# A two-layer language tower: bias through TensorE in the last MLP, sums through TensorE in the recurrence, and an earlier seam between the two

**Profile.** The page is one execution under the profiler, slowest core; times in us unless marked ns, Lnnn a source line. Parts: engine busy times, 40 slices in busy tenths (PEclk is TensorE's granted clock), DMA queues, the critical chain, the costliest instruction groups (busy, mean ns, idle before and its releaser), DMA issues. The chain is left out here.

```text
span 1983.9 us, 36760 instructions
## 1 busy us (share of the span) xinstructions
PE 1755.9 (89%) x11491; PEld 1311.3 (66%) x11506; DVE 1345.0 (68%) x4599; ACT 1227.9 (62%) x3350; POOL 469.1 (24%) x738
## 2 busy tenths in 40 slices
PE   6999999999999999959999799999996756887665
PEld 4788888888888888736666466777673235775443
DVE  5566666666666666524322388888886986998996
ACT  3565555555665555512322399898986775774997
POOL 6222222221222222120000233433330002332122
PEclk9999999999999999979999999999998987998887
DMA  8200000000000000060000000000000000000000
GB/s 206 27 1 1 0 1 0 1 0 1 0 1 0 1 0 0 1 224 1 0 1 0 1 2 0 0 0 0 0 0 1 1 1 0 1 1 1 22 33 32
DMA packets 17211, 27.93 MB, mean 14 GB/s; under 512 B 3024, under 2 KB 13904, under 8 KB 16720
## 3 DMA queue, kind: packets, MB, share of 16 engines
q1 hardware_dynamic: 15568, 22.53, 3.3%
q0 software_dynamic: 1536, 4.20, 1.6%
HBM read 22.52 MB, written 4.19 MB: 13 GB/s over the span
## 5 line engine op out<-in xcount | busy, mean ns | idle before, releaser
L505 ACT ACTIVATE t_pr<-t_sm,t_nmx 128x256 f32<-128x256 f32 x512 | 253.2, 496 | 88.9 <-DVE t_nmx L366 88.9
L366 DVE CUSTOM_DVE_ANT_0 t_sm<-t_ring,t_mask 128x256 f32<-128x256 f32 x512 | 181.5, 420 | 149.7 <-issue 99.5
L258 PE MATMUL t_ring<-t_xT,t_wqk 128*128 128x256 f32 x1024 | 233.5, 381 | 0.7 <-ACT t_xT L522 0.7
L514 ACT ACTIVATE t_at<-t_ring,t_bv 128x256 f32<-128x256 f32 x128 | 53.7, 471 | 255.1 <-PE t_ring L303 255.1
L258 PEld LDWEIGHTS t_ring<-t_xT,t_wqk 128*128 128x128 f32 x1024 | 190.9, 191 | 24.8 <-ACT t_xT L522 1.1
L899 ACT ACTIVATE m_hid<-m_psH,m_bias 128x512 f32<-128x512 f32 x64 | 44.0, 687 | 176.6 <-PE m_psH L821 176.6
L383 DVE TENSOR_SCALAR t_pr<-t_pr,t_rsu 128x256 f32<-128x256 f32 x512 | 147.0, 351 | 4.5
L1579 ACT ACTIVATE r_pr<-r_sm,r_nmx 128x256 f32<-128x256 f32 x256 | 130.4, 509 | 14.3 <-DVE r_nmx L1453 14.3
L821 PE MATMUL m_psH<-m_xT,m_w 128*128 128x512 f32 x256 | 123.6, 607 | 8.4 <-ACT m_xT L891 8.4
L528 ACT ACTIVATE t_pT<-t_ring 128x512 f32<-128x512 f32 x256 | 129.3, 581 | 0.0
L278 PE MATMUL t_ring<-t_qk 64*128 64x256 f32 x1024 | 128.1, 389 | 0.8 <-DVE t_qk L375 0.8
(11 more groups left out here) (290 smaller groups left out, 4021.4 us busy)
## 6 DMA issues: line engine op xcount, KB each, us to landing
out_dram<-b_res SPq DMA_DIRECT2D x16, 256.0 KB, 2.1
m_w<-in_mlp_W_dram SPq DMA_DIRECT2D x2, 1024.0 KB, 6.3
m_braw<-in_ter_w_dram SPq DMA_DIRECT2D x2, 1024.0 KB, 14.0
t_tokb<-in_tok_x_dram SPq DMA_DIRECT2D x1, 1920.0 KB
t_wqk<-in_tok_Wq_dram SPq DMA_DIRECT2D x4, 256.0 KB, 4.4
t_wqk<-in_tok_Wk_dram SPq DMA_DIRECT2D x4, 256.0 KB, 5.3
t_wv<-in_tok_Wv_dram SPq DMA_DIRECT2D x4, 256.0 KB, 6.3
t_wo<-in_tok_Wo_dram SPq DMA_DIRECT2D x1, 1024.0 KB
```

Source lines behind the costliest of these rows:

```text
L258: m = pe.matmul(out[:, j * T:(j + 1) * T], wqk[:, u, j, k, i * P:(i + 1) * P], xT[:, k, :], start=(k == 0), stop=(k == KB - 1))
L366: m = dve.tensor_tensor_reduce(sm[:, i, j, :], ps_in[:, t * T:(t + 1) * T], mask[:, par, t, :], -1.0, UNSET, ALU.add, ALU.min, nmx[:, i, j ...
L505: m = nc.scalar.activation(pr[:, par, i, j, :], sm[:, i, j, :], ACT.Exp, bias=nmx[:, i, j:j + 1], scale=-1.0, accum_out=su[:, i, j:j + 1])
```

**Timings so far.**

| what | before |
|---|---|
| device time, median of 3 | 1988.08 us |
| profiled execution, its own time | 1985.8 us |
| its span in the trace | 1983.9 us |
| busy over the span: TensorE, VectorE, ScalarE, GpSimd | 1755.9, 1345.0, 1227.9, 469.1 us |
| recurrence turn in the middle, from start to start of the kv product | 10.0 us |
| ternary turn, from start to start of the final sum | 8.73 us |
| last operation of the last recurrence turn on VectorE, first of the steady ternary turns | about 1831, about 1842 us |
| ScalarE, gelu of 1024 elements; scaled copy of 1024 elements | 1.05, 1.23 us |
| TensorE, the 256 transposes of the hidden rows | 18.1 us |

**Task.**

```python
# recurrence, per sequence b: mix with the token before, three projections, a decaying scan, norm, output projection
y = (norm(r * (first * kv + scan(decay, kv))) @ Wo)      # kv = k * v
H = H + y                                                # the sum that the change moves

# ternary MLP, per sequence u
def bitlinear(x, w, b):
    xn = rmsnorm(x)
    xq = activation_quant(xn)        # integers of -128..127, divided by a scale of the row
    wq = weight_quant(w)             # -1, 0, 1 by one scale of the matrix
    return xq @ wq.T + b
h = gelu(bitlinear(layernorm(H), w1, b1))    # 256 -> 1024
out = H + bitlinear(h, w2, b2)               # 1024 -> 256
```

**Modification.**

- Recurrence: the sum `H + y` is no longer a VectorE operation. TensorE multiplies H by the identity into the same PSUM tile ahead of the output projection, and ScalarE copies the sum back to H (`summed`). The tile of centred rows is doubled and its limits are taken a turn later.
- Ternary MLP: `biased` is gone. With the bias written as three bf16 parts and the reciprocal of each row's scale as three more, one more matmul per 512 columns adds bias / scale to the integers in PSUM; ScalarE's gelu reads PSUM and applies the row's scale itself. The parts of the bias are made once in the first MLP (`ternary_bias`), those of the reciprocals in two parts (`split_scales`), and one more transpose per sequence carries them into `xT`.
- The scaled copy of the hidden rows (`h_scaled`, ScalarE) becomes a VectorE operation in `h_integers`; one of the two rows operations of `quantise` goes from VectorE to ScalarE (`scaled_rows`).
- The order of stages changes on TensorE, ScalarE and VectorE; `up` waits for each half of its PSUM by itself.
- The scales' parts are split at sequence 10, no longer 12; the ternary turns start two recurrence turns earlier, and the recurrence runs one turn longer.

```diff
+                def ternary_bias():      # in the first MLP, group 7 of 8, ahead of residual(7)
+                    c = Chain(dve, b_chain, 0, 0)
+                    for half in range(2):
+                        dve.tensor_reduce(pick[:, half, :], ident[:, half * 64:half * 64 + 9].rearrange("p (i j) -> p j i", j=3),
+                                          AX.X, ALU.add)
+                    c.link(dve.tensor_scalar(b1s[:, 0, :], b1[:, :], 1.0, None, ALU.mult))
+                    dve.tensor_tensor(pick[:, 0, :], pick[:, 0, :], pick[:, 1, :], ALU.add)
+                    for part in range(2):
+                        c.link(dve.tensor_tensor(b1[:, :], b1[:, :], b1s[:, part, :], ALU.subtract))
+                        c.link(dve.tensor_scalar(b1s[:, part + 1, :], b1[:, :], 1.0, None, ALU.mult))
+                    c.link(dve.tensor_scalar(k["b1"][:, :], b1s[:, 0, :], pick[:, 0, 0:1], None, ALU.mult))
+                    for part in range(1, 3):
+                        c.link(dve.scalar_tensor_tensor(k["b1"][:, :], b1s[:, part, :], pick[:, 0, part:part + 1], k["b1"][:, :],
+                                                        ALU.mult, ALU.add))
...
 # recurrence, TensorE: out_proj
+                pe.matmul(psY[:, t, :], ident[:, :], H[:, b * NT + t, :], start=True, stop=False)
                 for kb in range(KB):
                     m = pe.matmul(psY[:, t, :], oT[:, kb, t * P:(t + 1) * P], wo[:, kb, :],
-                                  start=(kb == 0), stop=(kb == KB - 1))
+                                  start=False, stop=(kb == KB - 1))
 # recurrence, ScalarE
+        def summed(b):
+            act.wait_ge(y_done, b + 1)
+            nc.scalar.activation(H[:, b * NT:(b + 1) * NT, :], psY[:, :, :], ACT.Copy).then_inc(res, 1)
         def turn(b):
             staged(key_evac, b + 1)
+            staged(summed, b - 2)
             staged(affine, b - 1)
 # recurrence, VectorE
-        def residual(b):
-            dve.wait_ge(y_done, b + 1)
-            dve.tensor_tensor(H[:, b * NT:(b + 1) * NT, :], psY[:, :, :], H[:, b * NT:(b + 1) * NT, :], ALU.add
-                              ).then_inc(res, 1)
-            staged(residual, b - 2)
-            staged(peaks, b - 3)
+            staged(peaks, b - 4)
 # ternary MLP
-    PARTS = ((0, 3 * U // 4), (3 * U // 4, U))
+    PARTS = ((0, 10), (10, U))
+    def split_scales(eng, part):     # part 0 on VectorE, part 1 on GpSimd in ternary turn 3
+        c = slice(PARTS[part][0] * NT, PARTS[part][1] * NT)
+        chain = Chain(eng, s_chain, part, 5)
+        eng.wait_ge(inv_ready, part + 1)
+        for i in range(3):
+            chain.link(eng.tensor_scalar(parts[:, i, c], inv[:, c], 1.0, None, ALU.mult))
+            if i < 2:
+                chain.link(eng.tensor_tensor(inv[:, c], inv[:, c], parts[:, i, c], ALU.subtract))
+        chain.close()
+        eng.wait_ge(consts, 2)
+        for i in range(3):
+            x = parts[:, i, c]
+            three = bass.AP(tensor=x.tensor, offset=x.offset, ap=list(x.ap) + [[0, 3]])
+            m = eng.tensor_scalar(split[:, c, 3 * i:3 * i + 3], three, 1.0, None, ALU.mult)
+        m.then_inc(split_ready, 1)
 # TensorE: x_transposes
+            pe.wait_ge(split_ready, 1 if u < PARTS[0][1] else 2)
+            pe.transpose(psX[:, KB * T:KB * T + P], split[:, u * NT:(u + 1) * NT, :].rearrange("p t s -> p (t s)"), identb[:, :]
+                         ).then_inc(xt_done, 1)
 # TensorE: up
-            need(pe, y_ready, u)
             for t in range(NT):
+                need(pe, h_ready, (u - 1) * NT + t + 1)
+                rows = slice(t * (P // NT), (t + 1) * (P // NT))
                 for c in range(F // 512):
+                    out = psH[:, t, c * 512:(c + 1) * 512]
                     for kb in range(KB):
...
+                    m = pe.matmul(out, xT[rows, KB * T:KB * T + P], b1[rows, c * 512:(c + 1) * 512], start=False, stop=True)
+                m.then_inc(up_done, 1)
         def turn(u):
             staged(down, u - 1)
-            staged(x_transposes, u + 3)
             staged(up, u + 2)
             staged(h_transposes, u)
+            staged(x_transposes, u + 3)
 # ScalarE
-            nc.scalar.activation(xT[:, :, :], psX[:, :, 0:T], ACT.Copy).then_inc(xt_ready, 1)
+            nc.scalar.activation(xT[:, :], psX[:, 0:KB * T + P], ACT.Copy).then_inc(xt_ready, 1)
+        def scaled_rows(u):
+            act.wait_ge(scales_ready, 1 if u < PARTS[0][1] else 2)
+            need(act, xi_ready, u)
+            c = u * NT
+            nc.scalar.activation(xf[:, 0, :], H[:, c, :], ACT.Identity, bias=nmf[:, c:c + 1], scale=fac[:, c:c + 1]
+                                 ).then_inc(xf_act, 1)
         def gelu(u):
-            act.wait_ge(y_ready, u + 1)
             need(act, h_used, u - 1)
             for t in range(NT):
-                m = nc.scalar.activation(h[:, u % 2, t, :], y[:, t, :], ACT.Gelu)
-            m.then_inc(h_ready, 1)
+                c = u * NT + t
+                act.wait_ge(up_done, c + 1)
+                nc.scalar.activation(h[:, u % 2, t, :], psH[:, t, :], ACT.Gelu, scale=deq[:, c:c + 1]).then_inc(h_ready, 1)
-        def h_scaled(u):
-            act.wait_ge(fac2_ready, u + 1)
-            need(act, hi_ready, u)
-            for t in range(NT):
-                m = nc.scalar.activation(hf[:, t, :], h[:, u % 2, t, :], ACT.Identity, bias=magic[:, :],
-                                         scale=fac2[:, t:t + 1])
-            m.then_inc(h_used, 1)
         def turn(u):
+            staged(ht_evac, u - 1)
             staged(xt_evac, u + 2)
-            staged(ht_evac, u - 1)
             staged(gelu, u + 1)
-            staged(h_scaled, u)
+            staged(scaled_rows, u + 3)
             staged(squares, u + 1)
 # VectorE
-        def biased(u):
-            dve.wait_ge(up_done, u + 1)
-            need(dve, h_ready, u)
-            for t in range(NT):
-                c = u * NT + t
-                m = dve.scalar_tensor_tensor(y[:, t, :], psH[:, t, :], deq[:, c:c + 1], b1[:, :], ALU.mult, ALU.add)
-            m.then_inc(y_ready, 1)
         def h_integers(u):
+            dve.wait_ge(fac2_ready, u + 1)
+            need(dve, hi_ready, u)
+            for t in range(NT):
+                m = dve.tensor_scalar(hf[:, t, :], h[:, u % 2, t, :], fac2[:, t:t + 1], MAGIC, ALU.mult, ALU.add)
+            m.then_inc(h_used, 1)
...
         def turn(u):
-            staged(biased, u + 1)
             staged(h_scales, u)
+            staged(h_integers, u)
             staged(quantise, u + 3)
             staged(h_limits, u + 1)
-            staged(h_integers, u)
             staged(finish, u - 1)
 # the order of turns
-        AHEAD, BEHIND, LEAD = 4, 3, 4
+        AHEAD, BEHIND, SEAM = 4, 4, B - 2
...
-                if b >= B + BEHIND - LEAD:
-                    think(b - B - 2)
-            for u in range(1, B + 1):
+                if b >= SEAM:
+                    think(b - SEAM - 3)
+            for u in range(B + BEHIND - SEAM - 3, B + 1):
                 think(u)
```

More of the change, by code:

```diff
@@ L664, in kept_tensors @@
         w1=sb("w1", [P, KB, F], BF16), w2=sb("w2", [P, FJ, D], BF16), wmean=sb("wmean", [P, 2]),
-        b1=sb("b1", [P, F]), b2=sb("b2", [P, D]))
+        b1=sb("b1", [P, F], BF16), b2=sb("b2", [P, D]))
 def rotary_tensors(nc, ctx):
@@ L695, in token_mlp @@
         wsum = sb("wsum", [P, 2], F32)
+        b1 = sb("b1", [P, F], F32)
+        b1s = sb("b1s", [P, 3, F], BF16)
+        pick = sb("pick", [P, 2, 3], F32)
         wall = sb("wall", [P, 2], F32)
@@ L723, in token_mlp @@
         q_chain, w_quant, w_turned, w_ready, identb_ready = (s_(n) for n in ("q_chain", "w_quant", "w_turned", "w_ready", "identb_ready"))
-        t_chain, w_summed, w_all = (s_(n) for n in ("t_chain", "w_summed", "w_all"))
+        t_chain, w_summed, w_all, b_chain = (s_(n) for n in ("t_chain", "w_summed", "w_all", "b_chain"))
         bias_ready, rb_ready, bo_done, bo_ready = (s_(n) for n in ("bias_ready", "rb_ready", "bo_done", "bo_ready"))
@@ L745, in token_mlp @@
                       (k["lw"][:, :, :, :], ahead["rec_wkvr"]), (k["lwo"][:, :, :], ahead["rec_wo"]),
-                      (k["b1"][:, :], row(ahead["ter_b1"])), (k["b2"][:, :], row(ahead["ter_b2"]))]
+                      (b1[:, :], row(ahead["ter_b1"])), (k["b2"][:, :], row(ahead["ter_b2"]))]
         LOADED, QNT, ROT = 16 * len(loads), 16 * len(qnt_loads), 16 * len(rot_loads)
@@ L1062, in group @@
                         ternary_weights()
+                    if g == 7:
+                        ternary_bias()
                     residual(g)
@@ L1925, in recurrence @@
     st3 = sb("st3", [P, NT, 6], F32)
-    xc = sb("xc", [P, NT, D], F32)
+    xc = sb("xc", [P, 2, NT, D], F32)
     psX, psK, psV, psR = (banks["early"][:, i, :].rearrange("p (k t) -> p k t", k=KB) for i in range(4))
@@ L2082, in affine @@
             m.then_inc(ob_ready, 1)
+        def summed(b):
+            act.wait_ge(y_done, b + 1)
```

(96 more changed lines are left out.)

**After the run.** The kernel needs nearly the same time, 0.32% more.

The changed kernel takes 1993.18 us (median of 10 runs, 1990.69 to 1994.86), the kernel before, run beside it, 1986.58 us: a ratio of 1.0032, 95% interval 1.0023 to 1.0042. It is slower by 0.3%.

What follows compares the result with a forecast made beforehand. Each stage was bound by its busiest engine: VectorE in the recurrence, ScalarE and VectorE in the ternary stretch, then a ScalarE-TensorE loop. Recurrence 6 + ternary turns 15 + seam 10 = 31 us, 1988 to 1957 us, range 1943 to 1974.

Steps and rivals of the forecast that it cites:

- Engines' work: Ternary turn: VectorE falls from 8.4 to about 7.1 us, new 1024-element operations 0.7 each; ScalarE falls to about 7.0.
- The loop of ScalarE and TensorE: Ternary turn: hT copy, xT copy, first gelu, twelve matmuls, sixteen transposes and hand-overs take 7.6 to 8.5 us; 7.6 taken.
- the 15 us of the forecast: Ternary stretch: a turn falls from 8.73 to 7.6 us, over fourteen turns 15 us less.
- The recurrence: Recurrence turn of 10 us, paced by VectorE: the 0.68 us sum leaves, 0.6 us a turn over ten turns, 6 us less.
- The seam: Recurrence into ternary turns: starting two turns earlier saves one turn of all, less fuller shared turns and scales; net about 10 us.
- The sum: Whole kernel: 6 + 15 + 10 = 31 us less, 1988 to 1957 us.
- The way to the other side that the prediction named: Ternary loop: TensorE's waits drop it to half clock, turn about 11 us, ending near 2001 us; slower given 0.03.
- the other two terms: Recurrence, 6 us less, and the seam into the ternary turns, about 10 us less.

**Why the prediction was wrong.**

The forecast was 1957 us, 31 us less; the changed kernel takes 1993.18 us, 0.3% more than before. A ternary turn is the time from one final sum on GpSimd (the input row plus the MLP's result) to the next.

**The main cause.** The two bias operations that the change took from VectorE (2.47 us a turn) were also the cover of a loop through GpSimd. VectorE's last stage of a ternary turn releases GpSimd's final sum (1.27 us); the inverse root of the hidden rows' squares stands behind that sum in GpSimd's order (with hand-overs 2.5 us for both); and VectorE's first stage of the next turn needs the root. Without the bias in front, VectorE stands still for 2.51 us in every turn, and the turn is 9.87 us, where it was 8.73. With GpSimd's two stages exchanged and nothing else, the changed kernel takes 1974.62 us, 0.58% less than the kernel before, at 8.37 us a turn. With VectorE's last stage put ahead of its limits, so that 2.2 us of its own work cover the gap again, it takes 1971.44 us, at 8.21 us a turn. With 1.04 us more on GpSimd between sum and root, the turn grows by 1.00 us. And the kernel before, with all its work kept and only the hidden scales put ahead of the bias, goes from 8.73 to 12.12 us a turn and to 2031.18 us, in a single run. The exchange on GpSimd alone leaves the kernel before as it was, at a ratio of 0.9994.

**The step that failed.** The prediction took the new turn from each engine's work and from one loop of ScalarE and TensorE, 7.6 us. It counted the bias only as work to be removed, and gave GpSimd, which is busy for 13 of 50 us there, no place in the sum. The runs showed the loop through GpSimd in its place, 7.36 us of VectorE's work and a wait of 2.51. The chain that ended last in the kernel before had it: it alternated between GpSimd's final sum and root in every turn, with VectorE's turn between them put down as "issue".

```profile
1911.58 1.27 POOL b_res L2254
...
1913.21 0.71 POOL b_rs L2262
1913.92 6.36 issue
```

There bias and root ended 0.03 us apart, at 1913.89 and 1913.92.

**Engines' work: right.** VectorE was put at 7.1 us a turn and has 7.36 without its wait; the new operations at 0.7 each and take 0.75. ScalarE was put at 7.0 and has 7.1 (56.69 us busy in 79, at 9.87 a turn).

**The loop of ScalarE and TensorE: mis-sized.** It was summed as hT copy (ScalarE's copy of the transposed hidden rows), xT copy (that of the transposed input rows), first gelu, up and transposes: 7.6 to 8.5 us. 7.6 was chosen, with each of the twelve products of up at 0.21 us, because a fuller TensorE should keep its clock. Once the GpSimd wait is covered, TensorE does keep it (granted clock 1.00 from 1900 to 1912 us), and the loop is 8.21 us all the same: hT copy 1.93, down 1.76, up 3.41, transposes 1.11. The term that was too small is up, 3.41 us for 2.5. In the kernel before, at a granted clock of 1.00, the eight products of up, each over 128 rows, take 1.89 us, at most 0.24 each.

```profile
1916.29 1.89 PE L2289 MATMUL lb_early<-k_w,b_xT 128*128 128x512 bf16 x8
```

The four bias products, each over 64 rows only, add at least 1.5 us to that, 0.38 each: more than a product over 128 rows. The sum also had xT copy and first gelu where the loop runs through down, which stands ahead of up in TensorE's order and waits for the hT copy; that slip cost next to nothing, as the two were put at 1.8 us and down takes 1.76. With the transposes ahead of up, which takes up out of the loop, the turn fell to 7.7 to 7.8 us. So in the order of the change the ternary turns could not give the 15 us of the forecast: with the cover restored the stretch from the first to the last final sum is 121.0 us, 7.8 less than before. The change as made has 140.83, 12.04 more than the 128.79 of before.

**The recurrence: right.** Its turn fell from 10.0 to 9.44 us, and from the third to the fourteenth sequence it took 103.8 us for 108.9: 5 of the 6 us forecast. The room that TensorE was said to have is used up: it is busy for 49.56 of 50 us there, where it had been for 42.50.

**The seam: wrong.** Some 10 us were forecast from the earlier start. The first final sum, recurrence and seam together, comes 3.7 us earlier, not 16. Of what is missing, 2.8 us lie within what differs from run to run. The first product of key and value starts 1.1 us later than in the profiled run before (1663.01 us for 1661.91), and TensorE's third key product takes 3.47 us for 1.99, at a granted clock of 0.55 from 1673.7 to 1677.1 us, which puts the next product of key and value back by 1.7 us. Two variants of the kernel before, which differ from it only by an exchange of two stages in the last MLP, have that long product too (3.07 us with GpSimd's stages exchanged, 3.06 with the hidden scales ahead of the bias) and start at 1661.42 and 1660.34 us; the changed kernel's variants, alike up to there, start anywhere from 1660.65 to 1663.25.

The rest lies at the end of the recurrence. Its last two turns, with 3.6 us of scales, their parts and the first rows among them, take 18.55 us for 15.80, so that the last sequence's product of key and value starts at 1807.05 us, as late as before (1806.65). From there to the first final sum the changed kernel needs 39.7 us for 43.8. In these turns VectorE stands still for the one operation on the rows that went to ScalarE, 3.04, 6.48 and 2.50 us. In ScalarE's order it stands the first time behind the recurrence's norm, which waits 4.74 us for GpSimd, the second time behind a wait of 3.44 us for TensorE and gelu, the third time behind gelu:

```profile
1816.87 0.43 DVE L2445 TENSOR_SCALAR b_xi<-b_xf 128x512 bf16<-128x512 f32 x1 [3.04 <-issue]
...
1825.70 0.43 DVE L2445 TENSOR_SCALAR b_xi<-b_xf 128x512 bf16<-128x512 f32 x1 [6.48 <-ACT b_xf L2385]
...
1843.25 0.43 DVE L2445 TENSOR_SCALAR b_xi<-b_xf 128x512 bf16<-128x512 f32 x1 [2.50 <-issue]
```

These are read from the timeline of the changed kernel; what the seam would take without them was not tried, and is open.

**The sum.** By the spans: 12.0 us more between the final sums, 3.7 less ahead of them, 0.5 more behind: 8.8 us, 1992.7 against 1983.9. Against a forecast of 31 us less that is 39.8 us. The uncovered loop through GpSimd makes up 19.8 of them (140.83 against the 120.99 with the cover restored), the ternary turns' gain of 7.8 us for the 15 forecast 7.2, recurrence and seam 12.3 (the 2.8 among them), and the end 0.5.

**The way to the other side that the prediction named: not the cause.** TensorE was to wait, fall to half clock and stretch the loop to 11 us, near 2001 us (14 turns of 2.27 us more, less the 16 us of the other two terms, come to 2004). Half clock did come (granted clock 0.86 in that stretch, down 2.8 to 3.6 us instead of 1.9 in five turns of nine), but the turns are 9.86 to 9.89 us long with it and without it, the kernel before had 0.90 there, and with GpSimd's stages exchanged the granted clock is 1.00 in the same stretch. The mechanism itself showed once: with VectorE's last stage ahead of the limits and the transposes ahead of up, one turn took 11.48 us, in which TensorE waited 3.15 us and then ran up at a granted clock of 0.50, 6.0 us for 3.4.

**What to carry to other kernels.**

Work that is taken off a full engine may be what hides a round trip through an idle one: before removing or moving a stage, look which result comes back to the engine just when that stage ends, and follow that chain through the idle engine's program order. Sum every loop with all that the engine runs between the two hand-overs, also stages of another sequence, and take an instruction's price from a row of its own form: the products over 64 rows took 0.38 us or more here, those over 128 rows 0.24 or less. When no engine is full and the turn is longer than any engine's work, look for the stage that starts right behind a neighbour's end; the order of two stages on an idle engine was worth 18 us here, and the cover of 2.2 us of VectorE's own work 22.

**What the runs showed of the hardware.**

With GpSimd's stages exchanged, GpSimd's sum (two operands in SBUF, 128x512, 1.27 us) runs beside VectorE's small operations, and a `TENSOR_SCALAR` on 128x2 that takes 0.17 us elsewhere takes 1.27, in ten of ten steady turns:

```profile
L2459 DVE TENSOR_SCALAR b_sc<-b_sc 128x2 f32<-128x2 f32 x10 | 12.7, 1272 | 0.3
```

It ends 0.02 us after the sum, so it was held for the sum's whole length, 1.1 us a turn. Beside the same sum a `TENSOR_REDUCE` over 2048 columns took 2.27 us (with VectorE's last stage put ahead of the limits; 2.28 where no sum runs), and the bias operations of the kernel before, with one operand in PSUM, took 2.47 us for two (2.46 where no sum runs). The Trainium skill, "SBUF — State Buffer", section "Who interferes with whom", states that GpSimd shares a pair of SBUF ports with VectorE, that a VectorE `tensor_scalar` in a two-port mode is blocked for the whole of a GpSimd instruction that holds it, and that `tensor_reduce` never contends on Trainium2. The traces agree, with the 1.27 us of the held operation, which began 0.02 us behind the sum, and the 2.27 us above; in which mode the held operation ran no trace shows. Even an operation on two columns was held.
